# Attention and feed-forward block on eight cores: another order of the score maxima and of the closing chains

### What is the reference?

```python
x = x + layernorm(attention(layernorm(x)))       # q, k, v, rope, causal softmax, Wo, bo
n = layernorm(x)
h = silu(n @ w1.T * s1) * (n @ w2.T * s2)        # 512 wide
h = gelu(h @ h1.T * t1)                          # exact gelu
h = gelu(h @ h2.T * t2)
x = x + layernorm(h @ w3.T * s3)
```

### Which lines change?

Only the first unit's maxima stand ahead of the scores now; those of the second are placed by the plan, beside the first unit's scores and sums. The plan also places the chain of block 0, the scaling of w3 and the warm-up matmuls among the chains, with new weights `W`; the bias matmul of block 0's projection is issued ahead of the rest of it. The keys of groups 2 and 3 are copied in transfers of 2048 columns in place of 1024. GpSimd sets the rows of ones in KP at other points. Up-projections start on the high part before the low part is there. The last layer norm and the store go tile by tile, with one scale-and-add in place of a scale and an add.

```diff
-KEYS_LOAD = [CH] + (G - 1) * [T // OWN]
-FIRST_UNITS = 2
+KEYS_LOAD = [CH, T // OWN, T, T]
+FIRST_UNITS = 1
...
-W = (0.167, 0.0, 7.063, 4.433, 0.167, 4.388, 0.678, 0.184, 1, 4.868, 0.154)
+W = (0.185, 0, 7.83, 8.635, 0.161, 5.907, 0, 0.156, 2, 0.959, 0.193)
...
             pool.append(("half", halves))
             halves += 1
             cost = 1.49 if halves % 2 == 0 else 1.28
+        if halves == HALVES and ("w3", 0) not in pool and t["pool"] + 1.26 <= until:
+            t["pool"] += 1.26
+            pool.append(("w3", 0))
 
     def moments(end):
         nonlocal rstds
...
     def follow(e, end):
         kind, x = e[0], e[1]
-        if kind == "norm" and x == norm_before(1):
-            turns.append((end + hop, ("aturn", 1)))
+        if kind == "norm" and x in (norm_before(1), norm_before(0)):
+            turns.append((end + hop, ("aturn", ORDER[x][1])))
...
         if e[0] == "neg":
-            neg_row[e[1]] = 6.0 * e[1]
+            neg_row[e[1]] = 0.0
...
             dve.append(e)
             follow(e, t["dve"])
         found = []
-        if turns:
+        held = ("proj", 0) in dve and ("ln1", 0) not in dve
...
+            count = int((t["dve"] - t["pe"]) / 0.215)
+            if count > 0:
+                pe.append(("fill", count, st))
+                t["pe"] += 0.215 * count
             continue
...
             if kind == "max":
                 mx_at += 1
             t["pe"] = start + (0.44 if kind == "max" else 0.22)
-            t["dve"] = max(t["dve"], t["pe"] + hop) + (0.42 if kind == "max" else 0.4)
+            t["dve"] = max(t["dve"], t["pe"] + hop) + (
+                0.42 if kind == "max" else 0.4 if e[0] != "proj" else 1.1 if e[1] else 0.75)
             free[ring % MRING] = t["dve"] + hop
             ring += 1
             pe.append(e)
             dve.append(e)
+            if e == ("aturn", 0):
+                pe.append(("bias", 0))
+                t["pe"] += 0.42
             if e[0] == "neg":
...
-                if u < len(ORDER) - 1:
-                    turns.append((o_free, ("norm", u)))
+                turns.append((o_free, ("norm", u)))
             pv += 1
-    ending = [("norm", len(ORDER) - 1), ("aturn", 0), ("proj", 0), ("ln1", 0), ("ln2", 0), ("turn", 0)]
-    pool += [("rstd", rstds), ("rstd", rstds + 1)] + [("half", n) for n in range(halves, HALVES)] + [("rstd", rstds + 2)]
-    return pe + [e for e in ending if e[0] not in VECTOR_ONLY], dve + ending, act, pool
+    assert halves == HALVES and ("w3", 0) in pool
+    return pe, dve, act, pool
 
 
...
             spread_keys(1, 1)
             spread_keys(2, 0)
-            spread_keys(2, 1)
             load([(h2[:, :, :], h2_in.rearrange("(k p) n -> p k n", p=P), h2_loaded)])
             spread_keys(3, 0)
-            spread_keys(3, 1)
...
-            sp.wait_ge(out_ready, 1)
-            sp.dma_start(out_dram.rearrange("(j p) f -> p j f", p=P), yn[:, :, :]).then_inc(stored, 16)
-            sp.wait_ge(stored, 16)
+            for j in range(OWN):
+                sp.wait_ge(out_ready, j + 1)
+                sp.dma_start(out_dram[j * P:(j + 1) * P, :], yn[:, j, :]).then_inc(stored, 16)
+            sp.wait_ge(stored, 16 * OWN)
...
                 elif kind == "proj":
-                    pe.wait_ge(tail_loaded, 48)
-                    pe.wait_ge(ones_set, 1)
-                    nc.tensor.matmul(tile[:, 0:C], ones[:, :], bo[:, :], start=True, stop=False)
+                    if u:
+                        bias(u)
                     pe.wait_ge(ring_used, RING_INDEX["aturn", u] + 1)
                     last = nc.tensor.matmul(tile[:, 0:C], aT[:, u, :], wo[:, :], start=False, stop=True)
                 else:
                     pe.wait_ge(x2n_ready, 2 - e[1])
                     last = nc.tensor.transpose(tile[:, 0:P], yn[:, e[1], :], ident)
                 last.then_inc(ring_ready, 1)
+
+            def bias(j):
+
+                n = RING_INDEX["proj", j]
+                pe.wait_ge(ring_used, n - MRING + 1)
+                pe.wait_ge(tail_loaded, 48)
+                pe.wait_ge(ones_set, 1)
+                nc.tensor.matmul(ring_tile(n)[:, 0:C], ones[:, :], bo[:, :], start=True, stop=False)
...
-            firsts(8)
+            firsts(1)
...
-                if s >= SRING:
+                if s >= len(SLOTS) + SRING:
+                    pe.wait_ge(exp_done, len(SLOTS))
+                elif s >= SRING:
                     pe.wait_ge(exp_done, s - SRING + 1)
...
-            rests = {("norm", len(ORDER) - 1): 2, ("aturn", 0): 2, ("proj", 0): 2, ("turn", 0): 14}
             for e in PE_ORDER[len(FIRST):]:
-                if e in rests:
-                    pe.wait_ge(exp_done, len(SLOTS))
-                    warm_up(rests[e], SBANK)
...
+                elif e[0] == "bias":
+                    bias(e[1])
                 else:
                     ring_entry(e)
-            pe.wait_ge(ring_used, RING_TILES)
+            pe.wait_ge(x2_high, OWN)
             pe.wait_ge(w_split, W12_HALVES // 2)
...
                     for n, (w, x) in enumerate(PAIRS):
+                        if x and m == 0 and a == 0:
+                            pe.wait_ge(ring_used, RING_TILES)
                         last = nc.tensor.matmul(PS[:, m, a * ROWS:(a + 1) * ROWS],
...
             pe.wait_ge(w3_scaled, 1)
-            for k in range(FT):
-                pe.wait_ge(g2_done, k + 1)
-                for j in range(OWN):
+            for j in range(OWN):
+                for k in range(FT):
+                    if j == 0:
+                        pe.wait_ge(g2_done, k + 1)
                     last = nc.tensor.matmul(PS[:, 4 + j, 0:C], hC[:, k, j * P:(j + 1) * P], w3[:, k, :],
                                             start=(k == 0), stop=(k == FT - 1))
-            last.then_inc(y2_ready, 1)
+                last.then_inc(y2_ready, 1)
...
             nc.gpsimd.memset(mx[:, :, :].bitcast(f32), 0.0).then_inc(mx_zero, 1)
+            key_ones(1)
             x_rstd(0)
             nc.gpsimd.memset(mpart[:, :, :, :, :], LOWEST).then_inc(mpart_set, 1)
-            x_rstd(1)
-            key_ones(1)
-            x_rstd(2)
+            pool.wait_ge(xn_vector, 1)
             pool.wait_ge(kp_ones, 1)
             key_ones(2)
+            x_rstd(1)
+            pool.wait_ge(xn_vector, 2)
+            pool.wait_ge(kp_ones, 2)
+            key_ones(3)
+            x_rstd(2)
             k_low_part(0)
             k_low_part(1)
             x_rstd(3)
             pool.wait_ge(pack_loaded, 16)
             nc.gpsimd.tensor_copy(V[:, 0, :, D:VW], const("real").unsqueeze(1).broadcast_to([P, H, 1])
                                   ).then_inc(v_ones, 1)
-            pool.wait_ge(kp_ones, 2)
-            key_ones(3)
             k_low_part(2)
             k_low_part(3)
...
 
             def y_root(n):
-                width = OWN if n == 2 * OWN else 1
                 pool.wait_ge(y_var, n + 1)
-                nc.gpsimd.tensor_tensor(rstd[:, 0:width], var[:, 0:width], nhalf[:, 0:width],
-                                        ALU.pow).then_inc(y_rstd, 1)
+                nc.gpsimd.tensor_tensor(rstd[:, n:n + 1], var[:, n:n + 1], nhalf[:, 0:1], ALU.pow).then_inc(y_rstd, 1)
...
-                    y_root(n)
+            for j in range(OWN):
+                y_root(2 * OWN + j)
...
-            def norm_stats(sources, tiles, n):
-
-                for src, j in zip(sources, tiles):
-                    last = nc.vector.bn_stats(stats[:, j, :], src)
-                last.then_inc(y_stats, 1)
+            def norm_stats(src, j, n):
+
+                nc.vector.bn_stats(stats[:, j, :], src).then_inc(y_stats, 1)
                 dve.wait_ge(y_stats, n)
-                for j in tiles:
-                    last = nc.vector.bn_aggr(mv[:, j, :], stats[:, j, :])
-                last.then_inc(y_aggr, 1)
+                nc.vector.bn_aggr(mv[:, j, :], stats[:, j, :]).then_inc(y_aggr, 1)
                 dve.wait_ge(y_aggr, n)
-                nc.vector.tensor_scalar(var[:, 0:len(tiles)], mv[:, tiles[0]:tiles[-1] + 1, 1], EPS, None,
-                                        ALU.add).then_inc(y_var, 1)
-
-            def normed(dst, sources, tiles, n):
-                dve.wait_ge(y_rstd, n)
-                for src, j in zip(sources, tiles):
-                    last = nc.vector.tensor_scalar(dst[:, j, :], src, mv[:, j, 0:1],
-                                                   rstd[:, j - tiles[0]:j - tiles[0] + 1], ALU.subtract, ALU.mult)
-                return last
+                nc.vector.tensor_scalar(var[:, n - 1:n], mv[:, j, 1:2], EPS, None, ALU.add).then_inc(y_var, 1)
 
...
@@ -1084,21 +1093,28 @@
                     j = e[1]
                     if kind == "ln1":
 
-                        n = LN_INDEX[e]
+                        n = LN_COUNT["proj", j]
                         dve.wait_ge(y_rstd, n)
                         dve.wait_ge(own_loaded, 16)
```

(67 more changed lines are left out.)

### What does the profiler show before the change?

The page is one execution under the profiler, slowest core; times in us unless marked ns, Lnnn a source line. Parts: engine busy times, 40 slices in busy tenths (PEclk is TensorE's granted clock), DMA queues, the critical chain, the costliest instruction groups (busy, mean ns, idle before and its releaser), DMA issues.

```text
span 149.5 us, 3677 instructions; the slowest of 8 cores (147.1 to 149.5 us)
## 1 busy us (share of the span) xinstructions
PE 131.3 (88%) x1406; PEld 89.2 (60%) x1406; DVE 94.0 (63%) x255; ACT 69.2 (46%) x122; POOL 64.2 (43%) x115
## 2 busy tenths in 40 slices
PE   6998999997669999899999989999998993999950
PEld 2443774584257564566666756667875352999950
DVE  0358996895820399998798898787636345532123
ACT  2343589365034240196197097077754400576220
POOL 8045768222008389996996904001546014000010
PEclk9999999997555999999999999999997899599997
DMA  4999973482553793200000000000000000000001
GB/s 67 152 239 221 243 206 65 106 220 50 104 104 58 225 246 106 67 0 4 0 0 4 7 0 0 4 4 0 4 4 0 0 0 0 4 0 0 0 0 35
DMA packets 5761, 9.54 MB, mean 64 GB/s; under 512 B 945, under 2 KB 2482, under 8 KB 5746
## 3 DMA queue, kind: packets, MB, share of 16 engines
q1 hardware_dynamic: 5746, 9.32, 27.3%
HBM read 6.83 MB, written 0.13 MB: 47 GB/s over the span
## 4 chain that ended last, share of the span: by engine, by line
PE 39%; DVE 23%; issue 21%; ACT 7%; POOL 4%; DMA 3%; POOLq 1%; DVEq 0%; ACTq 0%
PE PS L642 8%; PE PS L618 7%; DVE added L1113 7%; PE PS L575 7%; DVE mpart L1116 6%; ACT PR L847 6%; PE PS L557 4%; PE PS L581 4%; DMA X<-in_x 3%; PE PS L509 3%; DVE XN L1005 1%; PE PS L538 1%; POOL rstd L893 1%; DVE stats L988 1%; DVE Q L1020 1%
## 5 line engine op out<-in xcount | busy, mean ns | idle before, releaser
L847 ACT ACTIVATE PR<-PS 128x1024 f32<-128x1024 f32 (+3 forms) x48 | 36.2, 811 | 28.6 <-PE PS L618 28.2
L1116 DVE TENSOR_REDUCE mpart<-PS 128x1 f32<-128x512 f32 x48 | 30.1, 682 | 9.3 <-PE PS L575 9.3
L575 PE MATMUL PS<-KP,QB 64*128 64x512 f32 x80 | 31.7, 499 | 1.2 <-DVE mpart L1113 0.6
L957 POOL TENSOR_SCALAR_AFFINE_SELECT PR<-PR 128x64 f32<-128x64 f32 x64 | 14.9, 259 | 35.2 <-ACT PR L847 35.0
L1113 DVE CUSTOM_DVE_ANT_0 added<-PS,maskb 128x512 f32<-128x512 f32 x32 | 22.1, 690 | 4.6 <-PE PS L575 0.3
L557 PE MATMUL PS<-warm 128*128 128x512 bf16 x82 | 23.8, 420 | 1.4 <-POOL warm L883 1.4
L618 PE MATMUL PS<-QB,KP 64*128 64x256 f32 (+3 forms) x192 | 22.6, 303 | 2.3 <-ACT PR L847 2.2
L642 PE MATMUL PS<-PR,values 128*32 128x128 f32 (+7 forms) x768 | 23.1, 258 | 0.6 <-ACT PR L847 0.6
L618 PEld LDWEIGHTS PS<-QB,KP 64*128 64x128 f32 x192 | 17.3, 196 | 6.0 <-ACT PR L847 5.0
L642 PEld LDWEIGHTS PS<-PR,values 128*32 128x32 f32 x768 | 16.7, 117 | 5.9 <-issue 3.8
L575 PEld LDWEIGHTS PS<-KP,QB 64*128 64x128 f32 x80 | 13.0, 191 | 12.1 <-DVE mpart L1116 3.6
(11 more groups left out here) (119 smaller groups left out, 187.3 us busy)
## 6 DMA issues: line engine op xcount, KB each, us to landing
h<-in_h SPq DMA_DIRECT2D x2, 1024.0 KB, 7.9
KP<-Khigh SPq DMA_DIRECT2D x24, 64.0 KB, 2.3
X<-in_x SPq DMA_DIRECT2D x4, 256.0 KB, 7.6
cos<-in_cos SPq DMA_DIRECT2D x4, 256.0 KB, 8.9
sin<-in_sin SPq DMA_DIRECT2D x4, 256.0 KB, 8.1
KP<-Klow SPq DMA_DIRECT2D x12, 64.0 KB, 2.4
w<-in_w SPq DMA_DIRECT2D x1, 512.0 KB, 8.1
w<-in_w SPq DMA_DIRECT2D x1, 256.0 KB, 4.1
```

Of the source, the lines that this page charges most:

```text
L575: last = nc.tensor.matmul(tile, queries, KP[rows, g, c * CH:(c + 1) * CH], start=True, stop=True)
L847: nc.scalar.activation(PR[:, s % PRING, :, :, :].rearrange("p m (k b) c -> p (m k) (b c)", k=KPS)[:, :, 0:width], PS[:, bank:bank + PAIRS_ ...
L957: nc.gpsimd.affine_select(out=edge, in_=edge, pattern=[[0, PAIRS_G], [0, PAIR], [CORES, STEP]], base=CORES - 1, channel_multiplier=-1, com ...
L1116: nc.vector.tensor_reduce(dst, tile, AX.X, ALU.max).then_inc(ring_used, 1)
```

### How fast was the old version?

| what | before |
|---|---|
| median of three runs | 152.02 us |
| profiled execution, its own time | 151.35 us |
| its span on the slowest core | 149.5 us |
| PE, DVE, ACT, POOL busy | 131.3, 94.0, 69.2, 64.2 us |
| mean granted TensorE clock of that core | 0.926 |
| XN's write by DVE (L1005, two tiles), first and second | 0.60 and 1.78 us |
| yn's write by DVE (L1074), block 1 and block 0 | 0.35 and 1.27 us |

### What did the forecast say?

The prediction took VectorE to pace the attention loop, with TensorE close behind. Its terms, 5.5 + 0.7 + 1.2 + 0.3 + 0.9 + 0.4 = 9.0 us, took 152.0 to 143.0 us, range 139.5 to 146.5.

### Faster or slower?

The kernel now needs 8.1% less time.

The changed kernel takes 0.9186 times the time of the kernel before, with a 95% interval of 0.9135 to 0.9237: 8.1% faster, about 12.4 of 152 us. The medians of all four runs of each are 143.46 and 154.68 us; in two runs of each some cores had a lower clock and took longer, the ratio leaves these out, and the others took 139.42 and 139.76 us against 151.91 and 152.02.

A forecast was written before the change was run, and what follows sets the result against it.

The forecast's parts named there:

- The wait of VectorE: Attention loop, behind the first two units: VectorE's idle 7.69 us can go, but later units leave little room; gain 5.5 us.
- The forecast's way to the other side: Attention loop: TensorE stays longer at half clock, the saved wait returns as many small ones; 152.5 us (within 2%: 0.05).
- The start: Before the loop: key-row memset no longer runs beside XN's write (1.78 us against 0.60), which delayed the root; gain 0.7 us.
- The late turn: At the end: last output copied by 116.25 but turned at 118.17; planned chains give about 1.2 of these 1.9 us.
- Bias matmul and scaling of w3: At the end: bias matmul ahead of the last projection, 0.3 us; w3's scaling moved from beside yn's write, 0.9 us.
- The last norm by tile: Kernel end: norm overlaps its first half, but second tile's products end later and there are two stores; gain 0.4 us.

### Why was the prediction right, and where its steps were off?

The direction was right: faster, forecast as 9.0 us and measured as 12.4. The time, 0.9186 of 152.0 or 139.6 us, lies just above the lower end of the forecast's range, 139.5 to 146.5 us, and it was that close only because three terms counted too high set off part of what was counted too low or left out. The main cause of the measured outcome is the place of the second unit's six reductions. Before, they stood ahead of all scores, and VectorE then idled 7.69 us on the profiled core (8.96 on another) while TensorE worked through two units. With that order alone changed the time fell from 151.63 to 146.35 us by the medians (143.41 in the fastest run), and with that order alone put back into the changed kernel it rose to 0.9616 times before, 6.5 us above the change's 0.9186.

Term by term:

- **The wait of VectorE, forecast 5.5 us, measured 7.2** by the medians of the cores, and 5.96 between the slowest cores. The mechanism was right and the term too small. The step that failed is that TensorE's unchanged work would leave the 12-reduction units little room and take back 2.2 us. With the order alone changed, no wait for a score tile in the whole loop was over 0.5 us on a core at full clock, and the loop, from the first to the last shift of the queries, was 63.5 us against 72.8. Of that, 2.4 us are TensorE's clock: with the old order and warm-up matmuls in its gaps it was 70.4 us on cores that held full clock. The other 6.8 us are the order. The traces show the room in another way: before, the loop less its one long wait was 64.0 to 64.2 us on each of the eight cores, and the changed kernel's loop takes 64.1 us where the clock holds. So the whole wait could go. The changed kernel does not get all of it: on five of eight cores the clock still falls to half (0.50 in 38 to 44 us on core 5, which is 1.2 of 2.4 GHz), and their loop takes 65.5 to 65.9 us. What took part of the gain back is the clock, and not a lack of room at full clock. The forecast's way to the other side, half clock that brings the wait back as many small ones, showed on one core with the order alone changed: at half clock from 36 to 58 us it waited eleven times for a score tile, 4.4 us in all, and its loop took 69.8 us, still less than before.
- **The start, forecast 0.7 us, measured 0.05.** VectorE's write of XN did shrink from 1.78 to 0.60 us. But the time was absorbed before the loop: with the memsets put back the write took 1.78 us again, the first shift started only 0.17 us later on the mean of the cores, and the two fastest runs took 138.93 and 139.62 us against 139.42 and 139.76. Two things absorbed it. The moved memsets now stand beside VectorE's small write of var ahead of a root (GpSimd's inverse square root for the norm): it took 0.17 us on every core before, and up to 0.67 us in the changed kernel, so one collision was traded for another. And on core 0 the write of XN ended 1.09 us earlier (11.92 against 13.01), but VectorE then waited 0.70 us for the load of x and 0.90 for TensorE (0.72 before), and started the same write of K at 17.26 us in both kernels. A long instruction was counted as if it stood on the chain to the loop.
- **The late turn, forecast 1.2 us, measured 1.03.** The last turn starts 0.42 us behind the start of the copy of its input, in place of 1.45 us on seven cores. The eighth, from which the forecast took its 1.9 us, was partly at half clock there and took 2.20. No run undid the planned ends alone, so this rests on the traces.
- **Bias matmul and scaling of w3, forecast 1.2 us, measured 0.42.** Between the slowest cores, the bias matmul ahead of the projection gave 0.22 us of the 0.3 forecast. The write of yn fell from 1.27 to 0.35 us as forecast, but the turn behind it came only 0.48 us closer: TensorE was in a row of 12 planned warm-up matmuls until 115.37 us, 0.59 us after yn was written (0.15 us before). Not forecast were 0.35 us from up-projections that start before the low part is there. And a new collision was left out, the largest miss: the sum and the statistics of block 1's second norm now stand on VectorE in the middle of block 0's chain. The bias add behind block 0's turn (aT) started 0.49 us after the last scaling of the heads before; now it starts 1.05 us after it (109.06 to 110.11). From turn to aT the chain is 0.60 us longer, from the projection on it is about 1.0 us shorter.
- **The last norm by tile, forecast 0.4 us, measured 0.6** (8.10 to 7.52 us from the start of the last gelu to the end, by the medians of the cores). It was 0.79 on core 0 and nothing on cores 2 and 3 (8.17 and 8.22), which ended 2.9 us behind VectorE's last write where core 0 ended 2.06 behind it.
- **Not forecast: the up-projections, 1.40 us.** Before, all cores fell to half clock there (0.51 in 126 to 128 us on core 0), behind a stretch in which TensorE first stood idle for 1.69 us and then for 0.71. Eight more warm-up matmuls in that idle time, and nothing else, kept 1.00 on all eight cores and cut the stretch from 15.10 to 13.62 us. The changed kernel fills that idle time with its planned warm-ups and takes 13.70. The dip stood in the profile's clock row; the prediction read only the one in the loop.
- **Not forecast: from the last shift to the last copy, 1.27 us**, from the new weights of the plan. With the old weights this stretch was 7.00 us in place of 5.79, the loop ahead of it 0.5 us shorter, and the time the same within its interval (0.9179 times before, against 0.9186). So it is a real shift within the kernel that is hardly a gain.

The two long writes also fit the Trainium skill, in "SBUF — State Buffer", section "SBUF: two separate sides": VectorE and GpSimd share a pair of ports under an exclusive lock, and between a VectorE instruction that needs the pair and one of GpSimd the one that starts first holds it for its whole length. The traces agree: the write of XN took 1.78 us beside a memset and 0.60 without one, that of yn 1.27 us beside GpSimd's multiply and 0.35 without, and both ended within 0.13 us of GpSimd's instruction (13.52 against 13.39 us, 125.15 against 125.07). On the clock the skill's "TensorE: Matmul & The Clock Gate", section "What's actually happening", says that it has two levels and follows how busy TensorE has been. The runs agree with both: the long dips stood at 0.50 and the rest at 1.00, and filled gaps moved the dips or took them away.

Open is why the clock falls on some cores of an execution and not on others: cores 0, 4 and 7 of the changed kernel kept 1.00 through 38 to 44 us and the other five did not, with the same instructions. So is why, with the order alone changed, one core kept full clock in the up-projections behind the idle 1.69 and 0.71 us that went with half clock on the seven others.

### What carries over to other kernels?

When two engines work through a list of units and the first few are done ahead, look for the long idle stretch of the pacing engine right behind them: work that it could do there, put ahead of the other engine's start, costs both of them time. Before pricing such a wait lower than its length, check that the later stages really lack room; here they had it. A shorter instruction counts only if the next common point of all chains moves, and a half-clock stretch late in a kernel is a term of its own that a few warm-up matmuls in the idle time ahead of it can win (here 1.5 us of that stretch for eight of them). Warm-up matmuls can also stand in the way: a row of 12 held a turn back by 0.44 us. And moving an instruction away from one collision is a gain only when it meets no other where it goes.

### What was not expected of the hardware?

- The granted clock of cores that run the same program differs within one execution: in 38 to 44 us it was 0.50 on core 5 and 1.00 on core 0 of the changed kernel. It is worth 1.8 us there (65.9 against 64.1 us in the loop), most of the 2.2 us between the slowest and the fastest core.
- The clock can fall behind the idle time, while TensorE is busy: before, the up-projections began at 126.31 us on the profiled core, back to back, and single products went from 0.28 to 0.41 us only from 127.5 on, after idle gaps that had ended by then. On core 3 of the same execution it fell earlier: the first product, at 124.06 us, already took 0.58 us. Filling the first gap was enough to stop it on all eight cores.
